# Four edits in a fused transformer block: row products in parts, PSUM banks, a deviation applied by the Gelu, and ternary weights on GpSimd

### What is the reference?

```python
h = _L0_tok_ref(x, W)                                # patches of 16x16x3 to 256 features
h = jnp.concatenate([h, txt], axis=1)                # 8 x (64 + 128) tokens = 1536 x 256
# attention on _layernorm(h)
q, k, v = (sigmoid(4.0 * (batchnorm(x @ Wm.T) - 1.0)) for Wm in (Wq, Wk, Wv))
vv = jnp.einsum('bhnd,bhne->bhde', v_h, v_h)         # 16 heads of 16
out = jnp.einsum('bhnd,bhde->bhne', heads(q * k) * scale, vv)
h = h + out @ Wp.T + bp
# feed-forward part on _layernorm(h)
def absmean(W):                                      # ternary weights
    gamma = jnp.mean(jnp.abs(W)) + EPS
    return jnp.sign(W / gamma) * jnp.minimum(jnp.round(jnp.abs(W / gamma)), 1.0)
y = jax.nn.gelu(x @ absmean(W_fc).T, approximate=False)
h = h + layernorm(y, ln_w, ln_b) @ absmean(W_proj).T
```

### What does the change do?

- The rows product: `row_parts` is split into a high part (ScalarE) and a low part (VectorE), both fp32r, and two fp32r products replace one in fp32.
- The first three output projections use banks 5, 2, 3 in place of 2, 3, 5; the first transposes of the second norm use bank 5, and the up products begin with banks 0 and 1 in place of 2 and 3.
- The second layer norm only subtracts the mean from the rows; the reciprocal deviation is the `scale` of the Gelu. The up product of the second tile of all has the transposes of the next pair between its high and its low half, and the Gelu of the first tile comes ahead of the second high part.
- The first half of the ternary down weights is made by GpSimd in two passes, a mask and a product with the sign, instead of by VectorE in one (`ternary_down(0)`).
- `qkv_affine_end(Q, 1)` stands ahead of `att_lo(0, 0)` on VectorE.

The diff:

```diff
--- before.py
+++ after.py
@@ -107,22 +107,22 @@
         use(("proj", first_tile(pair)), bank)
 
     def up(group, i):
-        use(("up", GROUP_TILES * group + i), 2 * ((i + 1) % 2))
+        use(("up", GROUP_TILES * group + i), 2 * (i % 2))
 
     def gT(group, i, bank=4):
         for c in (2 * i, 2 * i + 1):
             use(("gT", c, group), bank + c % 2)
 
-    proj(0, 2)
-    proj(1, 3)
-    proj(2, 5)
+    proj(0, 5)
+    proj(1, 2)
+    proj(2, 3)
     use(("mix", 1, 0), 0)
     use(("mix", 1, 1), 6)
     proj(3, 4)
     use(("mix", 1, 2), 7)
     use(("mix", 1, 3), 1)
     proj(4, 7)
-    use(("x2T", 0), 0)
+    use(("x2T", 0), 5)
     proj(5, 6)
     up(first, 0)
     use(("x2T", 1), 5)
@@ -223,6 +223,8 @@
         minus_half, _, _ = place("minus_half", [P, GROUP_TILES])
 
         row_parts, _, _ = place("row_parts", [4, 2, DIM])
+        row_parts_hi, _, _ = place("row_parts_hi", [4, 2, DIM], fp32r)
+        row_parts_lo, _, _ = place("row_parts_lo", [4, 2, DIM], fp32r)
         rows, _, _ = place("rows", [P, 2, DIM])
         row_weights, _, _ = place("row_weights", [P, HIDDEN_CHUNKS, 4], fp32r)
         norm_stats, _, _ = place("norm_stats", [P, 2, TILES, 6])
@@ -230,7 +232,6 @@
         norm_var, _, _ = place("norm_var", [P, 2, TILES])
         norm_rstd, _, _ = place("norm_rstd", [P, 2, TILES])
         norm_minus_mean, _, _ = place("norm_minus_mean", [P, TILES])
-        norm_offset, _, _ = place("norm_offset", [P, TILES])
         text_minus_mean, _, _ = place("text_minus_mean", [P, GROUP_TILES])
         text_offset, _, _ = place("text_offset", [P, GROUP_TILES])
         bn_stats, _, _ = place("bn_stats", [P, 3 * DIM_CHUNKS, GROUPS * 6])
@@ -307,7 +308,7 @@
         norm_var_ready, norm_rstd_ready = sem("norm_var_ready"), sem("norm_rstd_ready")
         text_minus_mean_ready, text_offset_ready = sem("text_minus_mean_ready"), sem("text_offset_ready")
         xn_ready, xn2_ready = [sem(f"xn_ready_n{n}") for n in range(GROUPS)], [sem(f"xn2_ready_p{pair}") for pair in range(PAIRS)]
-        minus_mean_ready, offset_ready = sem("minus_mean_ready"), sem("offset_ready")
+        minus_mean_ready = sem("minus_mean_ready")
         xT_hi_ready, xT_lo_ready = sem("xT_hi_ready"), sem("xT_lo_ready")
         bn_constants = sem("bn_constants")
         bn_stat, bn_moment = sem("bn_stat"), sem("bn_moment")
@@ -316,7 +317,8 @@
         sigmoid_ready = sem("sigmoid_ready")
         abs_ready, absmean_ready, threshold_ready = sem("abs_ready"), sem("absmean_ready"), sem("threshold_ready")
         sign_ready = sem("sign_ready")
-        up_ready, down_ready = sem("up_ready"), sem("down_ready")
+        up_ready, down_ready, down_pool_ready = sem("up_ready"), sem("down_ready"), sem("down_pool_ready")
+        down_mask_ready = sem("down_mask_ready")
         value_ready, gram_ready = sem("value_ready"), sem("gram_ready")
         qk_text_ready, qk_pool_ready = sem("qk_text_ready"), sem("qk_pool_ready")
         att_hi_ready, att_lo_ready = sem("att_hi_ready"), sem("att_lo_ready")
@@ -324,6 +326,7 @@
         h2_ready, h2_shifted = sem("h2_ready"), sem("h2_shifted")
         row_weight_hi_ready, row_weight_ready = sem("row_weight_hi_ready"), sem("row_weight_ready")
         row_parts_ready, rows_ready = sem("row_parts_ready"), sem("rows_ready")
+        row_parts_hi_ready, row_parts_lo_ready = sem("row_parts_hi_ready"), sem("row_parts_lo_ready")
         g_ready = sem("g_ready")
         g_stat, g_moment = sem("g_stat"), sem("g_moment")
         g_var_ready, g_rstd_ready = sem("g_var_ready"), sem("g_rstd_ready")
@@ -569,7 +572,7 @@
                 if c == DIM_CHUNKS - 1:
                     last.then_inc(bank_full[BANK[("proj", t0)]], 1)
 
-            def up(t, lows_ready=None):
+            def up(t, lows_ready=None, between=None):
 
                 claim(("up", t))
                 claim(("up2", t))
@@ -581,6 +584,8 @@
                     for k in range(DIM_CHUNKS):
                         w = up_sign[:, HIDDEN * k + 512 * half:HIDDEN * k + 512 * (half + 1)]
                         pe.matmul(bank, x2T_hi[:, k, at], w, start=(k == 0), stop=False)
+                if between is not None:
+                    transpose_x2(between)
                 if lows_ready is not None:
                     pe.wait_ge(xT_lo_ready, lows_ready)
                 for half in range(2):
@@ -669,7 +674,8 @@
             mix_image(0)
             ffn_rows = psum[0:4, BANK[("mix", *WITH_ROWS)], DIM:2 * DIM]
             pe.wait_ge(row_weight_ready, 1)
-            pe.wait_ge(down_ready, 2)
+            pe.wait_ge(down_ready, 1)
+            pe.wait_ge(down_pool_ready, 1)
             matmuls(ffn_rows, [(row_weights[:, c, :], down_sign[:, DIM * c:DIM * (c + 1)])
                                for c in range(HIDDEN_CHUNKS)]).then_inc(bank_full[BANK[("mix", *WITH_ROWS)]], 1)
             pe.wait_ge(w_proj_lo_ready, 1)
@@ -688,9 +694,9 @@
             for c in range(DIM_CHUNKS):
                 proj(5, c)
 
-            def up_tile(s, i):
+            def up_tile(s, i, between=None):
                 pair = 2 * s + i // 2
-                up(GROUP_TILES * order[s] + i, lows_ready=DIM_CHUNKS * GROUPS + pair + 1 if i % 2 == 0 else None)
+                up(GROUP_TILES * order[s] + i, DIM_CHUNKS * GROUPS + pair + 1 if i % 2 == 0 else None, between)
 
             def gT_pair(s, i):
 
@@ -701,15 +707,15 @@
 
             pe.wait_ge(up_ready, 2)
             up_tile(0, 0)
-            transpose_x2(1)
-            up_tile(0, 1)
+            up_tile(0, 1, between=1)
             up_tile(0, 2)
             transpose_x2(2)
             up_tile(0, 3)
             bank = claim(("rows",))
-            pe.wait_ge(row_parts_ready, 2)
-            pe.matmul(bank, ones[0:4, :], row_parts[:, :, :].rearrange("r a d -> r (a d)"), start=True, stop=True)\
-                .then_inc(bank_full[BANK[("rows",)]], 1)
+            pe.wait_ge(row_parts_hi_ready, 1)
+            pe.wait_ge(row_parts_lo_ready, 1)
+            matmuls(bank, [(ones[0:4, :].bitcast(fp32r), part[:, :, :].rearrange("r a d -> r (a d)"))
+                           for part in (row_parts_hi, row_parts_lo)]).then_inc(bank_full[BANK[("rows",)]], 1)
             up_tile(1, 0)
             transpose_x2(3)
             for i in range(GROUP_TILES):
@@ -747,11 +753,11 @@
             def xT_hi(k, group):
                 act.activation(xnT_hi[:, k, cols(group)], full(("xnT", k, group)), ACT.Copy).then_inc(xT_hi_ready, 1)
 
-            def normalise(pair):
-                act.wait_ge(offset_ready, 1)
+            def subtract_mean(pair):
+                act.wait_ge(minus_mean_ready, 1)
                 for t in range(first_tile(pair), first_tile(pair) + 2):
-                    act.activation(xn[:, t, :], h[:, t, :], ACT.Identity, bias=norm_offset[:, t:t + 1],
-                                   scale=norm_rstd[:, 1, t:t + 1]).then_inc(xn2_ready[pair], 1)
+                    act.activation(xn[:, t, :], h[:, t, :], ACT.Identity, bias=norm_minus_mean[:, t:t + 1])\
+                        .then_inc(xn2_ready[pair], 1)
 
             def x2_hi(pair):
                 at = slice(P * first_tile(pair), P * first_tile(pair) + 2 * P)
@@ -790,7 +796,9 @@
 
                     act.wait_ge(gT_lo_ready, HIDDEN_CHUNKS * (s - 1))
                     act.wait_ge(g_moment, GROUP_TILES * (s - 2) + i + 1)
-                act.activation(g[:, GROUP_TILES * (s % 2) + i, :], psum[:, bank:bank + 2, :], ACT.Gelu)\
+                act.wait_ge(norm_rstd_ready, GROUPS + 2 * s + i // 2 + 1)
+                act.activation(g[:, GROUP_TILES * (s % 2) + i, :], psum[:, bank:bank + 2, :], ACT.Gelu,
+                               scale=norm_rstd[:, 1, t:t + 1])\
                     .then_inc(g_ready, 1)
 
             def g_hi(s, i):
@@ -854,10 +862,12 @@
             for part in range(4):
                 att_hi(1, part)
             act.preload_act_table(ACT.Gelu)
+            act.wait_ge(row_parts_ready, 2)
+            act.activation(row_parts_hi[:, :, :], row_parts[:, :, :], ACT.Copy).then_inc(row_parts_hi_ready, 1)
             x2_hi(0)
-            normalise(1)
+            subtract_mean(1)
+            gelu(0, 0)
             x2_hi(1)
-            gelu(0, 0)
             gelu(0, 1)
             x2_hi(2)
             gelu(0, 2)
@@ -897,24 +907,18 @@
             def second_norm_scale(pair):
 
                 ts = slice(first_tile(pair), first_tile(pair) + 2)
+                if pair:
+                    pool.wait_ge(norm_moment, TILES + 2 * (pair + 1))
                 if pair == 1:
-                    pool.wait_ge(norm_moment, TILES + 2 * (pair + 1))
                     pool.tensor_scalar(norm_minus_mean[:, ts], norm_moments[:, 1, ts, 0], -1.0, None, ALU.mult)\
                         .then_inc(minus_mean_ready, 1)
+                if pair > 1:
+                    for t in range(first_tile(pair), first_tile(pair) + 2):
```

(33 more changed lines are left out.)

### What did one profiled run look like?

How to read it: one execution, slowest core, us unless ns; L and a number is a source line. 1 busy time by engine, 2 the same in 40 slices (tenths; PEclk the granted TensorE clock), 3 DMA queues, 4 the chain that set the end, 5 groups by cost and what they waited for, 6 DMA issues and landing times.

```text
span 127.5 us, 2535 instructions
## 1 busy us (share of the span) xinstructions
PE 122.8 (96%) x966; PEld 107.4 (84%) x966; DVE 100.1 (79%) x240; ACT 69.6 (55%) x106; POOL 59.6 (47%) x81
## 2 busy tenths in 40 slices
PE   6999999999999999899999999999999999999991
PEld 6888887888788897599977858898899899999990
DVE  0028698998989799968899699998899959995621
ACT  4001949996999460597036658797753556530000
POOL 1004303017580144159237999999899892200000
DMA  4899992011000300000000000000001110112212
GB/s 139 272 408 394 418 406 95 5 47 38 0 0 3 87 0 5 0 0 5 0 0 0 0 0 8 3 0 0 5 0 41 41 41 5 41 41 82 79 50 82
DMA packets 4620, 9.06 MB, mean 71 GB/s; under 512 B 640, under 2 KB 2688, under 8 KB 4352
## 3 DMA queue, kind: packets, MB, share of 16 engines
q1 hardware_dynamic: 4608, 8.90, 19.7%
HBM read 6.80 MB, written 1.57 MB: 66 GB/s over the span
## 4 chain that ended last, share of the span: by engine, by line
PE 49%; DVE 28%; POOL 7%; DMA 6%; issue 4%; ACT 2%; SPq 2%; DVEq 0%; POOLq 0%; ACTq 0%
PE psum L434 18%; PE psum L440 8%; PE psum L583 8%; PE psum L590 8%; DMA h<-text_in 6%; DVE bn_stats L1052 6%; POOL bn_rstd L921 3%; DVE norm_stats L1012 3%; DVE xnT_lo L1037 2%; DVE xn L1026 2%; DVE up_sign L1068 2%; DVE down_sign L1074 2%; PE psum L461 2%; POOL h L928 2%; PE psum L536 1%
## 5 line engine op out<-in xcount | busy, mean ns | idle before, releaser
L434 PE MATMUL psum<-down_sign,gT_hi 128*128 128x256 f32 x96 | 23.6, 286 | 0.0
L434 PE MATMUL psum<-down_sign,gT_lo 128*128 128x256 f32 x96 | 23.3, 283 | 0.0
L798 ACT ACTIVATE gT_hi<-psum,columns 128x512 fp32r<-128x512 f32 x24 | 15.1, 689 | 8.1 <-PE psum L440 8.1
L434 PEld LDWEIGHTS psum<-down_sign,gT_lo 128*128 128x128 f32 x96 | 18.4, 191 | 0.1
L434 PEld LDWEIGHTS psum<-down_sign,gT_hi 128*128 128x128 f32 x96 | 18.3, 191 | 0.1
L1132 DVE SCALAR_TENSOR_TENSOR gT_lo<-psum,columns,gT_hi 128x512 fp32r<-128x512 f32 x24 | 16.8, 743 | 1.6 <-ACT gT_hi L798 1.5
L793 ACT ACTIVATE g<-psum 128x1024 f32<-128x1024 f32 x12 | 12.3, 1026 | 5.6 <-PE psum L590 4.6
L1118 DVE BATCH_NORM_STATS2 g_stats<-g 128x6 f32<-128x512 f32 x24 | 15.2, 673 | 0.0
L766 ACT ACTIVATE act_qkv<-psum,bn_shift,bn_slope 128x512 f32<-128x512 f32 x18 | 12.7, 787 | 4.0 <-DVE bn_shift L1086 4.0
L1012 DVE BATCH_NORM_STATS2 norm_stats<-h 128x6 f32<-128x256 f32 x20 | 7.3, 414 | 9.3 <-DMA h<-text_in 9.2
L583 PE MATMUL psum<-up_sign,x2T_hi 128*128 128x512 f32 x48 | 13.9, 412 | 0.0
(11 more groups left out here) (108 smaller groups left out, 249.9 us busy)
## 6 DMA issues: line engine op xcount, KB each, us to landing
embed<-embed_in SPq DMA_DIRECT2D x6, 384.0 KB, 6.6
out<-h SPq DMA_DIRECT2D x12, 128.0 KB, 1.7
h<-text_in SPq DMA_DIRECT2D x2, 512.0 KB, 7.4
w_up<-w_up_in SPq DMA_DIRECT2D x1, 1024.0 KB, 9.9
w_down<-w_down_in SPq DMA_DIRECT2D x1, 1024.0 KB, 11.9
w_qkv<-w_qkv_in SPq DMA_DIRECT2D x1, 512.0 KB, 8.6
w_qkv<-w_qkv_in SPq DMA_DIRECT2D x1, 256.0 KB, 8.0
w_proj<-w_proj_in SPq DMA_DIRECT2D x1, 256.0 KB, 12.0
```

Source lines behind the costliest of these rows:

```text
L434: last = pe.matmul(dst, stationary, moving, start=(i == 0), stop=(i == len(pairs) - 1))
L798: act.activation(gT_hi[s % 2][:, c, :], full(("gT", c, order[s])), ACT.Copy, scale=ln_w[:, c:c + 1])\
```

### How fast was the old version?

| what | us |
|---|---|
| time, median of 3 runs (lowest to highest) | 128.76 (128.74 to 129.38) |
| profiled execution: its own time; its span | 129.3; 127.5 |
| TensorE busy in the span | 122.8 (96%), 966 matmuls |
| VectorE, ScalarE, GpSimd busy | 100.1, 69.6, 59.6 |
| 37.4 to 53.4 us (16.0): TensorE, VectorE, GpSimd busy | 15.60, 14.51, 4.62 |
| 53.4 to 67.5 us (14.1): TensorE, VectorE, GpSimd busy | 13.53, 11.98, 6.58 |
| 67.5 to 113.3 us (45.8): TensorE, VectorE, GpSimd busy | 45.80, 41.58, 37.62 |
| 113.3 to 127.5 us (14.2): TensorE, VectorE, GpSimd busy | 11.49, 6.54, 0.00 |

### What was expected?

TensorE was taken to bound the kernel from 67.5 us on, a chain through VectorE, GpSimd and ScalarE before that; 128.76 - 0.7 - 0.6 - 0.6 + 0.3 = 127.2 us, range 126.2 to 129.2, chance of faster 0.72.

### Did it help?

New time over old: 1.0057, so slower.

| | before | after |
|---|---|---|
| time, median of 9 runs each (lowest to highest), us | 128.88 (128.74 to 129.8) | 129.67 (129.33 to 130.42) |
| ratio to before, 95% interval | | 1.0057 (1.0036 to 1.0079) |
| profiled execution: its own time; its span, us | 129.3; 127.5 | 129.33; 127.5 |
| TensorE, VectorE, ScalarE, GpSimd busy, us | 122.8, 100.1, 69.6, 59.6 | 121.9, 101.7, 71.4, 62.9 |

A forecast was written before the change was run, and what follows sets the result against it.

The forecast's parts named there:

- a saving there moves the whole later block forward: Ahead of 67.5 us, on the waits through VectorE, GpSimd and ScalarE: any saving brings TensorE's later gapless block forward.
- the earlier rows without the deviation: Second layer norm's rows, made earlier without the deviation: claimed to change little, as TensorE was busy there.
- The ternary passes: Ahead of the last attention statistics: VectorE's 1.27 us product moves to GpSimd, ending some 0.5 us late; net gain 0.7 us.
- The slowing of the up products by the mask: GpSimd's mask runs beside VectorE's two ternary up products, 2.47 us on the chain; charged 0.3 us.
- the strongest way to the other side: The mask slows the up products fully, putting off the chain by about 2.9 us, against 0.3 charged; time 129.7 us.
- The rows in two parts: TensorE's rows product: two fp32r products take 0.5 us where one in fp32 took 1.12 us; 0.6 us gained.
- The transposes between the halves of an up tile: Behind the first up tile, TensorE's wait from 66.76 to 67.78 us shrinks to the transposes only; 0.6 us gained.

### Why was the prediction wrong?

The prediction took TensorE to be the only limit from 67.5 us on, because it had no gap there in the kernel before, and let every saving ahead of that point move the end. It forecast 127.2 us; 129.67 us was measured.

- **The step that failed: "a saving there moves the whole later block forward".** The savings did arrive. Counted from the landing of the first text load, TensorE was 1.13 us ahead at the start of the second group's up tiles, and 1.04 us ahead 8 us later. All of that and 0.68 us more were lost at one place there, where TensorE waits 1.28 us for VectorE, and the transposes behind the wait run slower as well. TensorE without a gap was not TensorE as the only limit: in the kernel before, VectorE's result was done only 0.45 us before TensorE used it at this place, and the prediction did not ask how far ahead it was.
- **The main cause of the measured outcome.** VectorE's small addition `g_var`, on four columns, is held off by GpSimd's series of eight row additions: 1.66 us in the changed kernel, 0.35 us before, 0.17 us alone. With GpSimd's next step, the power that needs `g_var`, put between the two runs of four additions, and nothing else changed, `g_var` took 0.17 us, the wait of TensorE was gone, and the kernel took 128.22 us in place of 129.67; the same edit in the kernel before left it at 129.03 us against 128.83. With four more additions at the end of the series, `g_var` took 4.75 us and the kernel 134.08 us in its one execution, 1.60 us of that by TensorE's lower clock after the longer wait. So in the changed kernel `g_var` is held off until the series ends, and this makes TensorE wait.
- **Which part of the change brought it about.** The prediction put the earlier rows without the deviation at next to nothing, because TensorE was busy there. They are what moved GpSimd's additions. These rows are quicker on GpSimd: two tiles took 1.83 us, where the subtraction and the product with the deviation took 2.43 us, and the subtraction no longer waits for the power. So the series of additions started 2.65 us earlier, counted from the landing, and `g_var`, only 0.51 us earlier, fell in its sixth addition in place of its third. With the ternary product back on VectorE and the rows product in fp32 again, so that the deviation, the moved transposes, the banks and one VectorE order were left of the change, `g_var` took 1.55 us and the kernel 129.45 us, 0.35% slower than before. That the deviation alone is enough is read from GpSimd's rows and was not run. An engine that was off the critical path became faster, and its next work collided with an instruction that TensorE was about to wait for.
- **The ternary passes, forecast to win 0.7 us:** they won 0.17 us up to the second group's up tiles. The two passes took 2.86 and 2.39 us, where 3.7 and 2.5 us had been estimated. With them back on VectorE, the time was 129.74 us, the same. VectorE's product of 1.27 us went, but at the start of the mask `bn_slope` took 1.08 us in place of 0.16, and VectorE waited 0.77 us in place of 0.67 for the first query power: 1.27 - 0.92 - 0.10 = 0.25 us.
- **The slowing of the up products by the mask, charged at 0.3 us and named as the strongest way to the other side:** it did not happen, 2.47 us with and without the mask. It was the right pair of engines and the wrong instructions: the long products were spared, `bn_slope` beside the mask and `g_var` beside the additions were not. That the time given for this case, 129.7 us (its own terms add up to 129.8), is nearly the measured one is chance.
- **The rows in two parts, forecast to win 0.6 us:** TensorE won 0.39 us (from 1.05 us between the starts of its neighbours to 0.66 us). Not weighed was VectorE's new instruction of 0.70 us for the low part: it stretched GpSimd's first subtraction of the mean from 1.84 to 2.35 us, and so put off the end of the series. With the rows in one product the kernel took 129.24 us, 0.43 us less than the changed kernel.
- **The transposes between the halves of an up tile, forecast at 0.6 us:** right. TensorE's lead went from 0.12 us at the first up tile to 0.95 us at the third. The third tile took 0.20 us longer than before, as its second half then waited for the low part from VectorE, and 0.75 us of lead were left at the fourth: 0.63 us won.

Without the collision the gain was still under the sum: with the power moved, the span was 1.1 us under that of before at the same landing of the text, and the medians 0.6 us (0.5%), where 1.56 us had been forecast.

The Trainium skill, "SBUF — State Buffer", section "Who interferes with whom", says that VectorE shares one pair of its SBUF ports with GpSimd, that `tensor_scalar` is among the instructions that can take that pair, in their two-port modes and where their operands allow it, and that whoever has it keeps it for a whole instruction while the other fully blocks. Read so that the pair is free between two instructions, `g_var` could lose one addition at most, by estimate 0.70 us, which is what an addition took in these traces; the traces agree that it blocks, and show more than the page says, 4.75 us across the rest of a series. `bn_slope` does not agree: it took 1.08 us and ended 1.7 us before the mask did. The same section lets an instruction of VectorE with two SBUF inputs contend with a GpSimd instruction that reads SBUF; the subtraction stretched from 1.84 to 2.35 us agrees, the up products beside the mask (2.47 us either way) were not slowed; whether the mask was, no run shows, as none has it alone.

Open: why `g_var` was let in after one addition in the kernel before (0.35 us, in the third addition) and only at the end of the series in the changed kernel and in four runs derived from it. In the five held-off cases `g_var` started in the sixth addition, in the kernel before, with and without the moved power, in the third. The runs show both, and not what decides.

### What carries over to other kernels?

A TensorE row without gaps says what the limit is at the present timing of the others; when a change lets TensorE come a microsecond earlier, look up how far ahead of it the engine is that feeds it (here 0.45 us, less than the gain of 1.1 us). When a change makes GpSimd faster or starts it earlier, list the small VectorE instructions that will then run beside its back-to-back work, and put a wait of GpSimd, which it has to make anyway, where they fall; here this was worth 1.45 us. A VectorE instruction of four columns with a duration of over a microsecond is not work, as the same one took 0.17 us with GpSimd waiting: look at what GpSimd did at its start and end.

### What did the runs show of the hardware that was not expected?

- A VectorE addition on four columns beside back-to-back GpSimd additions took 1.54 to 1.67 us in four kernels, and 4.75 us with four additions more; it ended each time within 0.1 us of the series.
- A one-column VectorE product that started 0.05 us after GpSimd's mask of 1024 columns took 1.08 us and ended while the mask, 2.86 us, was still going; the product of 1024 columns that ran wholly beside the mask, and the one behind it, took 2.47 us together as in the kernel before.
- After a wait of 4.19 us TensorE started again at a granted clock of 1.00, which is 2.4 GHz, and then went at 0.50, which is 1.2 GHz, before it rose again: the four products that took 1.17 us elsewhere took 2.05 us, and the same work up to the first down product took 10.02 us in place of 8.42. After the wait of 1.28 us in the changed kernel the granted clock stayed at 1.00.
- The Gelu with a deviation for each row as its scale took 1.12 us in place of 1.03 us for 1024 columns.
